# Capacity experts: dispatched rows in two halves, a shorter router, gates by column groups, shared weight tails

**Profiler page.** One profiled execution on the slowest core, in us unless ns is written; L12 is line 12 of the kernel. 1 busy time (PEld: TensorE's weight loads), 2 busy tenths in 40 slices (PEclk: granted clock), 3 DMA queues, 4 the chain that ended last, 5 costly groups with the idle time before them and its releaser, 6 DMA issues.

```text
span 2056.4 us, 25696 instructions
## 1 busy us (share of the span) xinstructions
PE 1643.4 (80%) x9216; PEld 1110.1 (54%) x9216; DVE 1343.0 (65%) x3028; ACT 991.4 (48%) x1724; POOL 488.2 (24%) x465
## 2 busy tenths in 40 slices
PE   4898299998599699649976987699694589997494
PEld 3776123333477578427864875488693222234494
DVE  6477488884568743584347667766784478883684
ACT  2453157786345355225535422542372358884272
POOL 4574000001567200110013323332404100001302
PEclk9799579999699799859989987997796579998697
DMA  4120633300111100100000000000471733300373
GB/s 137 35 69 12 111 53 47 47 1 1 55 58 54 62 1 1 58 15 1 1 28 10 1 15 28 1 1 1 134 218 56 147 45 47 47 1 1 108 217 98
DMA packets 116357, 103.84 MB, mean 50 GB/s; under 512 B 17968, under 2 KB 102032, under 8 KB 115984
## 3 DMA queue, kind: packets, MB, share of 16 engines
q1 hardware_dynamic: 114182, 98.00, 20.1%
q0 software_dynamic: 2048, 4.20, 0.6%
HBM read 88.41 MB, written 13.76 MB: 50 GB/s over the span
## 4 chain that ended last, share of the span: by engine, by line
PE 55%; DVE 25%; POOL 5%; ACT 5%; issue 4%; DMA 2%; another core or an unknown queue 2%; SPq 2%; POOLq 1%; DVEq 0%; ACTq 0%
PE bank L91 11%; PE bank L93 10%; PE bank L92 9%; PE bank L2295 5%; PE bank L2310 5%; PE bank L2267 4%; DVE mx L2479 4%; DVE xn L211 2%; PE bank L183 2%; PE bank L2274 2%; POOL xd L760 2%; POOL yg L1995 1%; DVE st L193 1%; DVE hl L1959 1%
## 5 line engine op out<-in xcount | busy, mean ns | idle before, releaser
L2479 DVE TENSOR_REDUCE mx<-bank 128x1 f32<-128x512 f32 (+1 forms) x512 | 323.8, 681 | 74.1 <-PE bank L2267 71.3
L2411 ACT ACTIVATE e<-bank 128x512 f32<-128x512 f32 x512 | 276.8, 597 | 63.3 <-PE bank L2295 60.5
L2295 PE MATMUL bank<-qq,kk 99*128 99x512 bf16 (+1 forms) x512 | 161.0, 394 | 2.2 <-ACT e L2411 1.8
L2545 POOL TENSOR_TENSOR osb<-ot,rc 128x128 f32<-128x128 f32 x32 | 13.0, 407 | 500.3 <-DVE rc L2504 500.3
L995 DVE TENSOR_TENSOR hl<-q,hh 128x512 fp32r<-128x512 f32 x64 | 44.3, 693 | 129.4 <-ACT hh L965 107.3
L183 PE MATMUL bank<-cf,xn 128*128 128x128 f32 x192 | 43.7, 370 | 100.1 <-DVE xn L211 87.6
L91 PE MATMUL bank<-wdh,midh 128*128 128x256 f32 (+1 forms) x384 | 117.6, 306 | 6.6 <-DVE x L1495 5.3
L203 POOL TENSOR_SCALAR rs<-mv 128x4 f32<-128x4 f32 x52 | 12.8, 246 | 435.8 <-DVE mv L197 435.4
L2395 ACT CAST qq<-bank 3x512 bf16<-3x512 f32 (+1 forms) x128 | 74.1, 579 | 79.5 <-PE bank L2274 76.3
L92 PE MATMUL bank<-wdl,midh 128*128 128x256 f32 (+1 forms) x384 | 112.4, 293 | 0.0
L93 PE MATMUL bank<-wdh,midl 128*128 128x256 f32 (+1 forms) x384 | 112.3, 292 | 0.0
(11 more groups left out here) (391 smaller groups left out, 4644.7 us busy)
## 6 DMA issues: line engine op xcount, KB each, us to landing
w<-in_L_ffn_W SPq DMA_DIRECT2D x30, 512.0 KB
w<-in_L_ffn_w_kernel SPq DMA_DIRECT2D x32, 344.0 KB
w<-in_L_ffn_W SPq DMA_DIRECT2D x30, 256.0 KB
qq<-scratch SPq DMA_DIRECT2D x18, 384.0 KB
wo<-in_L_ffn_wo_kernel SPq DMA_DIRECT2D x16, 320.0 KB
scratch<-e SPq DMA_DIRECT2D x36, 128.0 KB, 2.4
w<-in_L_ffn_W SPq DMA_DIRECT2D x30, 128.0 KB
sorted_y<-y SPq DMA_DIRECT2D x30, 128.0 KB, 1.8
```

Of the source, the lines that this page charges most:

```text
L2295: e.matmul(b_bank(t, u, j), keys(kk[0:K], t, b)[:, k * 128:(k + 1) * 128], queries(qq[0:K], t, b), start=True, stop=True).then_inc(*at_b.t ...
L2411: e.activation(er[u][:, j * 512:(j + 1) * 512], b_bank(t, u, j), ACT.Exp, bias=0.0, scale=scale).then_inc(*at_e.tick(n, t, u, j))
L2479: e.tensor_reduce(mxa[t % 3][:, o:o + nkb], bank[place_a["a", t, u, j]].rearrange("p (k n) -> p k n", k=nkb), X, ALU.max).then_inc(*at_max ...
```

**Timings so far.**

- median of 3 runs: 2044.87 us (2044.18 to 2045.45)
- profiled execution, own time: 2058.22 us
- profiled execution, span: 2056.4 us
- busy PE / DVE / ACT / POOL: 80% / 65% / 48% / 24%
- mean granted TensorE clock: 0.873
- chain that ended last: PE / DVE / POOL / ACT: 55% / 25% / 5% / 5%

**Task.**

```python
logits = einsum('GSM,ME->GSE', x, router_w)
raw = softmax(logits)
m1 = one_hot(argmax(raw)); rest = raw * (1.0 - m1); m2 = one_hot(argmax(rest))
p1 = cumsum(m1, axis=-2) - m1                       # place in the expert's queue
m1 = m1 * (p1 < C)
p2 = cumsum(m2, axis=-2) - m2 + m1_count[:, None, :]
m2 = m2 * (p2 < C)
combine = gate1 x one_hot(idx1) x one_hot(p1) + gate2 x one_hot(idx2) x one_hot(p2)
dispatch = (combine != 0)
expert_inputs = einsum('GSEC,GSM->EGCM', dispatch, x)
hidden = gelu(einsum('EGCM,EMH->EGCH', expert_inputs, w0)) * einsum('EGCM,EMH->EGCH', expert_inputs, w1)
out = einsum('EGCM,GSEC->GSM', einsum('EGCH,EHM->EGCM', hidden, wo), combine)
```

**Modification.**

- The four input chunks are split into high and low parts within the layer norm, by ScalarE (`halve_act`) and GpSimd (`halve_pool`), ahead of the stage's barrier.
- The router makes the two masks directly in bf16 and takes the second largest from the exponentials; the division by their sum follows after the one-hot tiles. The steps of the chain are 18.
- The gather writes high and low rows into separate PSUM banks, and ScalarE copies both. The fp32 copy and GpSimd's subtraction go.
- The gates of the slots: the gates of the tokens, padded to 32 columns, are the stationary operand, four token groups go to four groups of 32 output partitions, and eight matmuls with the identity spread the result. Two banks and a second place in the order of the work are used; one transpose of `d` moves from the first expert to later ones, so the last of them falls to the last expert.
- The last 48 columns of `w1` (with 16 before them) are loaded behind `w0`, so that the last hidden tile takes three matmuls for both weights.

```diff
+            def halve_act(q, c):
+                q.wait_ge(*xn_set.at(m, c))
+                q.e.copy(part(hi, c), part(xn, c)).then_inc(*x_hi.tick(m, c))
+            def halve_pool(q, c):
+                q.wait_ge(*x_hi.at(m, c))
+                q.e.tensor_tensor(part(lo, c), part(xn, c), part(hi, c).bitcast(F32), ALU.subtract).then_inc(*x_lo.tick(m, c))
...
 finish_act, c >= 2, after features_act(q, m, c - 2, stage):
+                    pre.halve_act(q, c - 2)
 finish_pool, after stats_pool(q, m, c, var, rstd):
+                if c >= 2:
+                    pre.halve_pool(q, c - 2)
 begin_act:
             for c in (2, 3):
                 features_act(q, m, c, stage)
+            pre.halve_act(q, 2)
             if pre.route is not None:
                 q.wait_ge(*route_mm.at(m))
                 q.e.copy(lg_sb[:, :], bank[stage.banks["logits"]][:, 0:128]).then_inc(*logits.tick(m))
+            pre.halve_act(q, 3)
 begin_pool:
             norm_pool(q, m, 3)
+            for c in (2, 3):
+                pre.halve_pool(q, c)
...
 TensorE, gather
                 for g in range(8):
-                    p = bank[g % 3]
                     if g >= 3:
-                        q.wait_ge(*xd_hi.at(n, g - 3))
-                    for j in range(2):
-                        q.wait_ge(*one_hot.at(n, t))
-                        e.matmul(p, xs[0][:, u], d[t], start=(j == 0), stop=False)
-                        a = e.matmul(p, xs[1][:, u], d[t], start=False, stop=(j == 1))
-                    a.then_inc(*dispatched.tick(n, g))
+                        q.wait_ge(*xd_set.at(n, g - 3))
+                    for z in range(2):
+                        for j in range(2):
+                            t = 2 * g + j
+                            q.wait_ge(*one_hot.at(n, t))
+                            a = e.matmul(bank[2 * (g % 3) + z], xs[z][:, t * 128:(t + 1) * 128], d[t], start=(j == 0), stop=(j == 1))
+                        a.then_inc(*dispatched.tick(n, g, z))
 TensorE, up
-                    mm3(e, p0[0:fn, :], ...)
-                    mm3(e, p1[0:fn, :], ...).then_inc(*up_done.tick(n, i, f))
+                    if f < 5:
+                        mm3(e, p0, ...)
+                        a = mm3(e, p1, ...)
+                    else:
+                        a = mm3(e, p0[0:112, :], [wh[i % 2][0][:, 640:752], w_in[i % 3][0][1][:, 640:752]], xe)
+                    a.then_inc(*up_done.tick(n, i, f))
 TensorE, place
-                        for g in range(8):
+                        for h in range(2):
+                            for j in range(2):
+                                for g in range(4):
+                                    t = 8 * h + 2 * g + j
+                                    a = e.matmul(bank[6 + h][32 * g:32 * g + 32, :], G[:, t, :], d[t].bitcast(F32),
+                                                 start=(j == 0), stop=(j == 1), skip_group_check=True)
+                            a.then_inc(*rank.tick(n, "gates", h))
+                    elif use[0] == "spread":
+                        for h in range(2):
+                            q.wait_ge(*ct_set.at(n, "gates", h))
                             for k in range(4):
-                                for j in range(2):
-                                    a = e.matmul(bank[7][:, (4 * g + k) * 16:(4 * g + k + 1) * 16], d[2 * g + j][:, k * 128:(k + 1) * 128],
-                                                 G[:, 2 * g + j, :, :].rearrange("p z e -> p (z e)"), start=(j == 0), stop=(j == 1))
-                        a.then_inc(*rank.tick(n, "gates"))
+                                a = e.matmul(bank[6 + h].rearrange("p (g k n) -> p k g n", g=4, k=4)[:, k, :, :],
+                                             eoq[h][:, k * 128:(k + 1) * 128], ident, start=True, stop=True)
+                        a.then_inc(*rank.tick(n, "spread"))
 ScalarE
-                for c in range(CHUNKS):
-                    q.wait_ge(*xn_set.at(n, c))
-                    e.copy(xs[0][:, s], flat(xn)[:, s]).then_inc(*x_hi.tick(n, c))
...
-                    e.copy(full[g % 4], bank[g % 3])
-                    e.copy(xd[:, :, 0, g * 64:(g + 1) * 64], ...).then_inc(*xd_hi.tick(n, g))
+                    for z in range(2):
+                        q.wait_ge(*dispatched.at(n, g, z))
+                        a = e.copy(xd[:, :, z, g * 64:(g + 1) * 64], bank[2 * (g % 3) + z].rearrange("p (e c) -> p e c", e=8))
+                    a.then_inc(*xd_set.tick(n, g))
...
+                    elif use[0] == "gates":
+                        for h in range(2):
+                            q.wait_ge(*rank.at(n, "gates", h))
+                            e.copy(eoq[h], bank[6 + h]).then_inc(*ct_set.tick(n, "gates", h))
 VectorE
-                router_dve(q, n, te3(lg_sb[:, :]), raw, tmp, mx)
-                argmax_dve(q, raw, m1, mx, tmp, vm)
-                e.tensor_copy(m1b, ...)
-                chain(e.tensor_tensor(rest, raw, m1, ALU.mult))
-                chain(e.tensor_tensor(rest, raw, rest, ALU.subtract))
-                argmax_dve(q, rest, m2, mx, tmp, vm)
-                e.tensor_copy(m2b, ...)
+                def first_largest(v, mask, number, *shifted):
+                    chain(e.tensor_reduce(mx, v, X, ALU.max))
+                    e.tensor_tensor(diff, v, bc8(mx), ALU.subtract).then_inc(*step.tick(*shifted))
+                    q.wait_ge(*step.now())
+                    chain(e.scalar_tensor_tensor(tmp, diff, 0.0, te3(cF("ridx")), ALU.is_equal, ALU.mult))
+                    chain(e.tensor_reduce(vm, tmp, X, ALU.max))
+                    e.tensor_tensor(mask, tmp, bc8(vm), ALU.is_equal).then_inc(*mask_set.tick(n, number))
+                    q.wait_ge(*mask_set.now())
+                first_largest(te3(lg_sb[:, :]), m1, 1, "shifted", n)
+                q.wait_ge(*exp_set.at(n))
+                chain(e.scalar_tensor_tensor(rest, m1, 0.5, ex, ALU.is_lt, ALU.mult))
+                first_largest(rest, m2, 2)
...
+                chain(e.tensor_reduce(mx, ex, X, ALU.add))
+                chain(e.reciprocal(mx, mx))
+                e.scalar_tensor_tensor(G[:, :, 0:8], ex, 0.5, bc8(mx), ALU.mult, ALU.mult).then_inc(*gates_set.tick(n, "tokens"))
 GpSimd
-                for c in range(CHUNKS):
-                    q.wait_ge(*x_hi.at(n, c))
-                    e.tensor_tensor(xs[1][:, s], flat(xn)[:, s], xs[0][:, s].bitcast(F32), ALU.subtract).then_inc(*x_lo.tick(n, c))
+                e.memset(G[:, :, 8:32], 0.0).then_inc(*w_lo.tick(n, "pad"))
...
-                for g in range(8):
-                    q.wait_ge(*xd_hi.at(n, g))
-                    e.tensor_tensor(xd[:, :, 1, g * 64:(g + 1) * 64], ..., ALU.subtract).then_inc(*xd_set.tick(n, g))
 loads
-                    for k in range(2):
-                        e.dma_start(w_in[i % 3][k][0], ins[f"L0_ffn_w{k}_kernel"][i]).then_inc(*in_load[i % 2].land(n, i))
+                    w0, w1 = (ins[f"L0_ffn_w{k}_kernel"][i] for k in range(2))
+                    e.dma_start(w_in[i % 3][0][0][:, 0:FH], w0).then_inc(*in_load[i % 2].land(n, i))
+                    e.dma_start(w_in[i % 3][0][0][:, FH:FH + 64], w1[:, FH - 64:FH]).then_inc(*in_load[i % 2].land(n, i))
+                    e.dma_start(w_in[i % 3][1][0], w1[:, 0:640]).then_inc(*in_load[i % 2].land(n, i))
```

More of the change, by code:

```diff
@@ L76, with __init__ @@
 class Pre:
-    def __init__(self, sp, buf, pe=None, act=None, dve=None, pool=None, late=None, route=None):
+    def __init__(self, sp, buf, pe=None, act=None, dve=None, pool=None, late=None, route=None, halve_act=None, halve_pool=None):
         nothing = lambda q: None
+        none = lambda q, c: None
         self.sp, self.buf, self.route = sp, buf, route
+        self.halve_act, self.halve_pool = halve_act or none, halve_pool or none
         self.pe, self.act, self.dve, self.pool, self.late = (f or nothing for f in (pe, act, dve, pool, late))
@@ L301, in begin_act, with begin_pool @@
                 q.e.copy(lg_sb[:, :], bank[stage.banks["logits"]][:, 0:128]).then_inc(*logits.tick(m))
+            pre.halve_act(q, 3)
         def begin_dve(q, m):
             norm_dve(q, m, 3)
-        def begin_pool(q, m):
+        def begin_pool(q, m, pre):
             norm_pool(q, m, 3)
+            for c in (2, 3):
+                pre.halve_pool(q, c)
         def barrier(q, m):
@@ L343, in argmax_dve @@
             q.wait_ge(*step.now())
-        xd_hi, xd_set = (signal(n) for n in ("xd_hi", "xd_set"))
+        xd_set = signal("xd_set")
         in_load = [signal("in_load0"), signal("in_load1")]
@@ L359, in sp @@
                 q.e.dma_start(rw, ins["L0_ffn_router_w"]).then_inc(*pre_in[m % 2].land(m))
-            return Pre(sp, None, route=rw)
+            xn = XN[m % 2][:, :, :].rearrange("p t n -> p (t n)")
+            hi, lo = XNr[1 - m % 2], XTr[1 - m % 2]
+            part = lambda z, c: z[:, c * 512:(c + 1) * 512]
+            def halve_act(q, c):
[4 more added lines that the diff above has]
```

(118 more changed lines are left out.)

**Effect.** Change in run time: -1.5%.

The changed kernel takes 2012.62 us (median of 4 runs, 2010.41 to 2015.06); the kernel before, run beside it, 2044.53 us. The ratio is 0.9845, 95% interval 0.9828 to 0.9862: 31.9 us less.

A forecast was written before the change was run, and what follows sets the result against it. In both expert stages it took a serial start (router on VectorE, gather waiting for GpSimd), then TensorE, as limit. Per stage 7.5 - 2 + 4.5 + 3 + 3.5 - 0.7, about 16; twice, about 31: 2014 us, likely 1998 to 2038.

The forecast's parts named there:

- the expert loop: Eight experts of each capacity-expert stage: 3.5 us saved by fewer up-projection matmuls, 0.7 lost by the moved transpose.
- Gather: First one-hot tile to last copy in each expert stage: 15 instead of 19.6 us, 4.5 saved.
- Gates: Slot gates in each expert stage: column groups side by side take 8.5 instead of 11.40 us, 3 saved.
- the feared case: Gates: column groups run one after another at low clock, some 30 us, total about 2050 us; slower given 0.09.
- Router: Start of each expert stage: 18 VectorE steps plus one wait take some 6.6 instead of 14.3 us, 7.5 saved.
- Halving ahead of the barrier: Before each stage's barrier: last chunk's ScalarE copy and GpSimd subtraction add about 2 us.
- Weight tails: Up-projection: 3 of 54 matmuls go per expert, 5 us over 8 experts, perhaps 3.5 surviving GpSimd and VectorE stalls.
- Last transpose at the end: End of each expert stage: the last transpose moves there, 0.7 us lost.

**Why the prediction came out near, and where its steps failed.**

The total was forecast at 2014 us and measured at 2012.6, but the terms of the sum were wrong in both directions and cancelled; that the total fits is luck. Along the traces of the first stage, before and after, the gates and the clock around them gave 10.3 us where 3 were forecast, and the expert loop lost 5.1 us where 2.8 were to be gained. The other terms lay closer: 8.5 us from the router, 5.1 from the gather, 3.8 lost by the earlier halving. Together that is 15.1 us, against some 16 forecast.

The main cause of the gain is the gather and the gates. GpSimd's eight subtractions left the way of the gather, and the gates shrank from 11.40 to 3.57 us. With the gather alone as before (high and low rows in one bank, GpSimd subtracting) the kernel takes 2032.9 us (20.2 more), with the gates alone as before (64 matmuls of 16 columns) 2023.2 (10.6 more), with both as before 2045.1, as slow as the kernel before (ratio 1.0006, interval 0.9991 to 1.0021). So beside the old gather and gates, the shorter router, the earlier halving and the shared weight tails together change nothing that can be measured. What each part is worth depends on what stands beside it: put back one at a time, the five parts add up to 20.9 us, not 31.9.

- **Gather, forecast 4.5 us per stage.** The mechanism was right: GpSimd's eight subtractions set its pace, and they left the path. Between the traces before and after, the stretch from the first one-hot tile to the first up matmul fell from 19.75 to 14.61 us, 5.1 us, near the forecast. Its worth was mis-sized: putting the old gather back alone costs 10 us per stage. In the trace of that kernel the stretch takes 23.1 us, 8.5 more than in the changed one, since GpSimd's work and VectorE's one-hot tiles then stretch each other, and the half clock that follows costs another 1.6 us.
- **Gates, forecast 3 us per stage at the low clock.** The column groups do run side by side: 16 plain fp32 products in 3.57 us, four at a time, so the feared case, groups one after another in some 30 us, did not come. In the traces the gates fell from 11.40 to 3.57 us, 7.8 us, part of it the clock: put back alone, behind the new gather, the old gates take 8.68 us. By the medians that costs 10.6 us in all (runs from 2018.0 to 2026.5), but the trace shows only 2.4 us in the first stage up to the eighth output. The rest is not traced to the changed code, so the size for the gates alone stays open.
- **The clock, missing from the sum.** Before, TensorE stood idle between GpSimd's steps in the gather (busy 10.64 of 19.80 us), and the granted clock was 0.82 there, 0.64 in the first up matmuls and 0.59 in the gates. After, it is busy 11.14 of 14.60 us and the clock is 1.00 in all three. The forecast took the low clock as given and put the products at it; this is the step that failed for the gates.
- **Router, forecast 7.5 us per stage.** The chain did shrink by 8.5 us (14.27 to 5.78), but with the old chain put back the kernel takes 2014.3 us, 1.6 more in both stages together, within the spread of the runs. What failed is the overlap: the one-hot tiles now start while GpSimd splits the first weights, and the two slow each other. In the kernel with the old router the first one-hot tile comes 4.2 us later and the first up matmul only 1.7. Eight one-hot tiles take 7.86 us instead of 4.91, and GpSimd's two weight splits 4.12 instead of 3.27. The third and fourth tile, beside the split, take 2.29 and 2.02 us, the others about 0.68. The next two fences show it, the changed kernel's timeline first, then that of the kernel before.

```profile
36.02 7.86 DVE L677 TENSOR_TENSOR d<-cf,pos 128x512 fp32r<-128x512 f32 x8
...
36.80 4.12 POOL L763 TENSOR_TENSOR wl<-w,wh 128x752 fp32r<-128x752 f32 x2 [6.06 <-ACT wh L570]
```

```profile
33.32 3.27 POOL L735 TENSOR_TENSOR wl<-w,wh 128x688 fp32r<-128x688 f32 x2
...
40.73 4.91 DVE L644 TENSOR_TENSOR d<-cf,pos 128x512 fp32r<-128x512 f32 x8
```

- **Halving ahead of the barrier, forecast to cost 2 us.** It delays the first router step by 3.8 us in stage one (26.46 to 30.24) and by 2.8 in stage two (9.63 to 12.41 us behind the last addition to `x`). The copy and the subtraction ahead of the barrier cost about the 2 us forecast. What the forecast left out is that GpSimd's subtraction runs beside the layer norm, whose four steps on a chunk then take 2.05 us instead of 1.11: the logits are copied at 28.02 instead of 26.09 us; the changed kernel's timeline:

```profile
13.72 1.11 DVE L213 TENSOR_SCALAR xn<-x,mv,rs 128x128 f32<-128x128 f32 x4 [1.48 <-POOL rs L208]
17.50 2.05 DVE L213 TENSOR_SCALAR xn<-x,mv,rs 128x128 f32<-128x128 f32 x4 [1.47 <-POOL rs L208]
...
17.44 1.26 POOL L380 TENSOR_TENSOR xT1r<-xn,xn1r 128x512 fp32r<-128x512 f32 x1
```

 With the halving put back behind the barrier the kernel takes 2008.3 us, no slower: the move bought nothing that can be measured.
- **Weight tails, forecast to gain 3.5 us per stage.** The last hidden tile's 48 columns share one product for both weights, three matmuls fewer per expert. This step failed by its sign: with the tails as before the kernel takes 2005.4 us, 7.2 less. That TensorE was busy 28.00 of 28.00 us was read as TensorE setting the loop; but GpSimd and VectorE were close behind (22 of 28 us each), and in the fourth and sixth expert, where VectorE also weights the outputs, they set it. There TensorE, done sooner, waits (2.39 us up to 107, 2.84 us up to 138), and towards the end of the second wait its clock fell to half for 6.8 us. In the eighth expert it waits 0.66 and 1.43 us, and the clock falls again for 3.4 us. From the first expert's output to the eighth's it takes 104.3 us, against 100.5 with the old tails, where there is no half clock in the loop. With the shared tails but their three matmuls run twice, so that TensorE has needless work instead of idle time, it is 101.4 us, also without half clock, and 2009.5 us in all. By the medians the idle time and its clock are then some 3 of the 7 us; in the traces the eighth output of the first stage comes 2.4 us earlier with the needless work, 4.1 us with the old tails. What makes up the rest was not isolated; GpSimd's wider split of the first up weight (752 columns instead of 688) and the product's factor from other partitions are left as candidates.
- **Last transpose at the end, forecast 0.7 us.** From the seventh to the eighth output it was 11.6 us before; with the old tails, where that transpose also comes last, 12.9: about 1.3 us. In the changed kernel it is 14.4, with the second half clock in it. This is read from the traces and was not tried by itself.

The clock inside the loop varies from run to run: in the kernel with the halving put back, a like wait of 2.85 us in the first stage brought no fall, one of 2.81 us in the second did (609 to 613 us). The changed kernel's four runs lie at 2010.4, 2011.0, 2014.2 and 2015.1 us, so differences of 2 to 4 us between these kernels should be read with care.

GpSimd and VectorE stretch each other also where no DMA runs: with the old gather put back, four one-hot tiles beside GpSimd's subtractions take 4.65 us instead of 2.48. The Trainium skill, page "GPSIMD Engine Reference", section "Specifications", says that GpSimd's SBUF interfaces are shared with VectorE, with contention when a VectorE instruction has two SBUF inputs or runs in a two-port mode. The trace agrees with it: the two one-hot tiles beside GpSimd's split, with two SBUF inputs each, took 2.29 and 2.02 us, the others about 0.68 us.

**What to carry to other kernels.**

Shorten the step that starves the engine you need next: without GpSimd's eight subtractions the gather became 5.1 us shorter, and TensorE came to the next stretches at full clock: the first twelve up matmuls took 3.0 us instead of 4.5. An engine that is busy all the time in the profile need not set the pace alone; before taking work from it, see whether its neighbours stand at 80% and wait for each other, for then the saved time becomes a wait and can cost the clock. Work moved ahead of a barrier is not free if it shares an engine, or an engine's memory path, with the chain that leads to that barrier.

**What the runs showed of the hardware.**

- Four column groups of plain fp32 products of 512 columns run truly at once: a group of four takes 0.86 us, sixteen 3.57 us. The Trainium skill, page "TensorE: Matmul & The Clock Gate", section "Measured speedup vs the span model", gives 2.38 times for three column tiles of 32; the trace agrees in kind, with four at a time.
- More TensorE work did not make the program slower: with 24 needless matmuls per stage it took 2009.5 us instead of 2012.6. The ranges of the runs do not meet (2007.4 to 2010.0, 2010.4 to 2015.1), but the intervals of the ratios to the kernel before overlap (0.9807 to 0.9847, 0.9828 to 0.9862), so that it is faster is likely and not shown.
- While the old gates' 64 matmuls of 16 columns ran behind the new gather, the granted clock fell to half, although TensorE was busy for all of their 8.68 us: it was 1.00 up to 58 us and 0.50 from 59 us on. The up matmuls before them took 0.23 us, those after 0.43 us.
